# Patch embedding of a vision tower: tokens read by TensorE with a step from eight shifted image copies, K = 128, no alignment on ScalarE

## The chip, the cores and the metric

The kernel runs on one core of one Trainium2 chip. The metric is the device time of one execution in microseconds (us); lower is better.

## What is computed

The input is 64 images of 3 x 224 x 224 numbers in fp32. Each image is cut into 16 x 16 patches, three consecutive patches (in the order channel, patch row, patch column) make one token of 768 numbers, 196 tokens an image, and a matrix W takes them to 192 channels. A masked attention with 12 heads and a mixture of eight experts (top 2, a capacity for each) follow, each with a residual.

```python
def _patchify(x, p):
    B, C, H, W = x.shape
    Hp, Wp = (H // p, W // p)
    xu = x.reshape(B, C, Hp, p, Wp, p).transpose(0, 1, 2, 4, 3, 5)
    num_patches = Hp * Wp
    return xu.reshape(B, num_patches, -1)
...
h = jnp.einsum('bnd,hd->bnh', patches, W) + b
h = h + _L0_attn_ref(_layernorm(h, axis=-1), e, p, ln_w, W_qk, W_o, wte)
h = h + _L0_ffn_ref(_layernorm(h, axis=-1), gate_w, w13, w2, norm_w)
```

An image's 42 x 14 patches of 256 numbers give the 196 tokens of 768. The attention subtracts the mean row of `wte` (50257 x 192) from its values.

## The kernel before

The program is written engine by engine, with semaphores between them: TensorE (PE) does matmuls and transposes, VectorE (DVE), ScalarE (ACT) and GpSimd (POOL) the elementwise work, and SyncE (SP) issues the DMAs. Each engine, and SP's DMA queue, works in program order.

**Stages.** First a start of some 200 us: SP loads the small weights, the token matrix W (PE transposes it into `wtok`), image 0, W_o, and then `wte` in 28 pieces of 1344 KB, which DVE sums (L931) and PE adds up (L495). Then the attention stage: `over_steps` runs 67 steps, t = -1 to 65. The first three and the last six are written out; the steps between run in a loop of 29 turns with two steps each (`Fori`). Last comes the expert stage in chunks of 490 rows.

**One step.** Step t does the heads of image t in 12 slots (s = 0 to 11), ends the work of images t-1 and t-2, and prepares images t+1, t+2 and t+3. On PE the scores of a head are L582, the transposes of the softmax L590, the product with the values L603 to L613, the projection L626. The function `tok` (L564) multiplies tokens and weights: for image t+2 in slots 5 to 11 of step t, and for the same image in slots 0 to 3 of step t+1, by the list TOK_STEPS. DVE adds the bias and copies the result to `hbuf` (L1051) in slot 4, normalizes in slot 7, and PE transposes `xn` in slot 9 (L653). ACT makes the factors `L` of the next head (L809) and the exponentials (L828); DVE makes the low halves of `L` (L979, L982) and of the transposed softmax (L990).

**The tokens.** The row of an image that SP loads lies in `ximg`: 96 partitions hold 16 rows of a patch x 2 shifts of the row by 8 x 3 groups of rows. ACT's `align` (L789) copies it in nine pieces into `xtok`, where the eight numbers q of a half patch row lie side by side, so that a token's three patches stand in the three groups of 32 partitions. `xtok` has two buffers, taken in turn by images. PE then reads 98 tokens with a step of 8 numbers, K = 96, in eight matmuls (q = 0 to 7) for each half of the image, fp32. An fp32 matmul stands as two records in the trace, with a weight load (PEld) each; the tokens are the weights that are loaded, `wtok` streams.

```python
for half in (0, 1):
    src = x[bass.ds(at.t, 1), :, :, 8 * half:8 * half + XCOLS].rearrange("o c h w -> (o c h) w")
    src = src.rearrange("(m g r) w -> g r m w", g=3, r=PATCH)
...
mm = pe.matmul(pACC[0:R, half * E:half * E + E], xtok[:, at.par, R * half:R * half + R, q],
               wtok[:, q, :], start=(q == 0), stop=(q == 7))
```

**The order around the change.** `load_x` (L362) issues the image's DMAs on SP, after a wait until ACT has aligned the image before. Image 1 is loaded in the middle of `wte`. In step t, SP issues the load of image t+3, then, in the steps -1, 0 and 1, a third of the fill of BUF (`empty_slots`, L418: 22, 22 and 20 DMAs of 375 KB), then waits for the result `hout` of image t-2 (slot 11) and stores it (L433). POOL waits at the end of step 1 until the whole fill has landed. ACT aligns image t+3 in slots 3 to 11 of step t.

Of the kernel before, what the change touches and what calls it, by code (L numbers as in the profile page):

```python
# [28 lines left out]
E = 192  # L29
# [24 lines left out]
TOK_STEPS = [3, 2, 2, 2, 1, 1, 1, 1, 1, 1, 1]  # L54
# [3 lines left out]
XCOLS = SIDE - 8  # L58
# [18 lines left out]
def build(nc, x, tok_W, tok_b, ln_w, W_qk, W_o, wte, gate_w, w13, w2, norm_w, out):  # L77
    ctx = ExitStack()
    with ctx:
# [29 lines left out]
        wtok = sb("wtok", [96, 8, E])  # L109
# [10 lines left out]
        raw2 = sb("raw2", [64, 2304])  # L120
        small = sb("small", [12, 6, 256])
# [49 lines left out]
        rows = sb("rows", [R, 2, 5, ROW])  # L171
        zT = sb("zT", [128, 2, 3, CHUNK], F16)
# [35 lines left out]
        x_in = sem("x_in")  # L208
        x_al = sem("x_al")
        tok_done = sem("tok_done")  # L210
# [141 lines left out]
        def _(sp):  # L352
            def load_x(at):

                wait_first(sp, x_al, 9 * at.t)
                for half in (0, 1):
                    src = x[bass.ds(at.t, 1), :, :, 8 * half:8 * half + XCOLS].rearrange("o c h w -> (o c h) w")
                    src = src.rearrange("(m g r) w -> g r m w", g=3, r=PATCH)  # L360
                    for g in range(3):
                        sp.dma_start(X[32 * g + half:32 * g + 32:2, 0:GRID * SIDE].rearrange("p (m w) -> p m w", w=SIDE)[:, :, 0:XCOLS],  # L362
                                     src[g]).then_inc(x_in, 16)
# [34 lines left out]
            sp.wait_ge(pt_done, 17)  # L398
# [6 lines left out]
            for k in range(3, WCHUNKS):  # L405
# [15 lines left out]
            def step(at, nxt, main, prev, prev2):  # L421
                if nxt:
                    a = at.shift(3)
                    if not (isinstance(a.t, int) and a.t >= IMAGES):
                        load_x(a)
# [4 lines left out]
                if prev2:  # L430
# [3 lines left out]
                                 hout[:, a.par]).then_inc(hout_out[a.par], 16)  # L434

# [34 lines left out]
        def _(pe):  # L470
# [13 lines left out]
            for q in range(8):  # L484
# [892 lines left out]
```

## Time and profile before

| | |
|---|---|
| median of 3 runs | 3954.23 us (3953.89 to 3974.33) |
| profiled execution | 3993.67 us, span 3991.8 us |
| busy: PE, DVE, ACT, POOL | 3544.0, 2963.2, 2710.0, 2224.6 us |
| mean granted clock of TensorE | 0.965 |
| matmuls of the patch embedding (L564), busy | 551.6 us |
| alignment on ACT (L789), busy | 367.0 us |

The profiler took one execution, which ran 39.4 us longer than the median. The span runs from the first to the last instruction. "Busy" of PE is no measure of its peak, since matmuls overlap; an engine's idle time costs nothing unless it is the one that is waited for. The granted clock is that of TensorE: 1.00 is 2.4 GHz, and it falls to 1.2 GHz at times, in which a stretch shows a mean between.

### The profile page before, as it was taken

To read this page: it belongs to the slowest core of one execution; us is meant where nothing else is said; L and a number is where in the kernel's file an instruction comes from. 1 tells how busy PE (TensorE), PEld (TensorE's weight loads), DVE (VectorE), ACT (ScalarE), POOL (GpSimd) and SP (SyncE) were. 2 spreads that over 40 slices of the span, in tenths; PEclk is the share of its full clock that TensorE was granted. 3 is DMA by queue.
4 is the path that set the end of the run, shared out by engine and by line. 5 is a ranking of instruction groups with operands and counts; after the bars stand their busy time and mean duration, and the time that the engine had idled before them with its cause. 6 is when DMAs were issued, how large, how long until landed. Compare 5 with 4: busy or idle time off the path is not lost.

```text
span 3991.8 us, 113926 instructions
## 1 busy us (share of the span) xinstructions
PE 3544.0 (89%) x34868; PEld 3031.0 (76%) x34868; DVE 2963.2 (74%) x10928; ACT 2710.0 (68%) x8224; POOL 2224.6 (56%) x4063
## 2 busy tenths in 40 slices
PE   2289999999999999999999999999979999999994
PEld 1188888888888888888888888889856666666663
DVE  6879989898888888888888889889944444444431
ACT  1188888788788788788788778788735545555552
POOL 0046656555556556556556556556646656566664
PEclk9999999999999999999999999999989999999997
DMA  7871211211211211211111211111023333333335
GB/s 231 274 240 35 51 35 37 49 35 36 49 35 39 46 35 36 49 35 41 45 35 38 47 35 43 42 35 39 11 49 60 62 59 60 58 63 60 59 55 122
DMA packets 209003, 245.98 MB, mean 62 GB/s; under 512 B 37897, under 2 KB 188346, under 8 KB 204666
## 3 DMA queue, kind: packets, MB, share of 16 engines
q1 hardware_dynamic: 155258, 195.48, 18.1%
q0 software_dynamic: 53248, 43.84, 7.8%
q8 instruction: 316, 5.18, 0.6%
q14 instruction: 181, 1.48, 0.1%
HBM read 161.21 MB, written 87.61 MB: 62 GB/s over the span
## 4 chain that ended last, share of the span: by engine, by line
PE 35%; DVE 28%; issue 19%; POOL 11%; ACT 3%; SPq 1%; DVEq 1%; DMA 1%; POOLq 1%; ACTq 0%
PE banks L626 7%; POOL SUM L1347 7%; PE banks L582 6%; DVE PT L990 4%; PE banks L564 4%; PE banks L518 4%; DVE L L982 3%; PE banks L721 3%; DVE banks L968 3%; PE banks L590 3%; DVE L L979 3%; PE banks L610 2%; PE banks L603 2%; DVE OT L1152 2%; DVE wpart L931 2%
## 5 line engine op out<-in xcount | busy, mean ns | idle before, releaser
L1260 POOL TENSOR_SCALAR P<-P,rinv,nreg 98x98 f32<-98x98 f32 (+1 forms) x1536 | 795.6, 527 | 846.6 <-DVE rinv L1007 841.2
L1347 POOL DMA_INDIRECT SUM<-stream,desti x320 | 523.6, 1636 | 352.5 <-issue 337.7
L626 PE MATMUL banks<-wo,OT 128*98 128x192 f16 x6912 | 655.8, 251 | 26.6 <-DVE OT L1152 25.5
L828 ACT ACTIVATE P<-banks,nm 98x98 f32<-98x98 f32 (+1 forms) x1536 | 570.4, 377 | 143.7 <-DVE nm L968 140.5
L582 PE MATMUL banks<-XT,L 128*98 128x98 f16 (+1 forms) x7680 | 655.5, 234 | 1.7 <-DVE L L982 1.7
L626 PEld LDWEIGHTS banks<-wo,OT 128*98 128x98 f16 x6912 | 600.3, 127 | 49.6 <-DVE OT L1152 46.3
L809 ACT ACTIVATE L<-xT,q 128x196 f16<-128x196 f32 x1536 | 617.7, 452 | 9.3
L518 PE MATMUL banks<-zT,w13t 128*128 128x490 f16 x2560 | 574.9, 372 | 19.9 <-DVE w2t L953 11.5
L564 PE MATMUL banks<-wtok,X 96*98 96x192 f32 x2048 | 551.6, 379 | 0.7 <-DVE hbuf L1051 0.7
L582 PEld LDWEIGHTS banks<-XT,L 128*98 128x98 f16 x7680 | 540.1, 130 | 3.3 <-DVE L L982 2.3
L1172 DVE TENSOR_TENSOR raw<-banks,raw 128x490 f32<-128x490 f32 x256 | 171.1, 668 | 483.3 <-ACT raw L869 477.1
L816 ACT ACTIVATE PT<-banks 98x294 f16<-98x294 f32 x768 | 310.9, 405 | 246.9 <-PE banks L590 246.5
L968 DVE CUSTOM_DVE_ANT_0 banks<-banks,mask 98x98 f32<-98x98 f32 (+1 forms) x1536 | 437.2, 324 | 4.4 <-issue 0.7
L518 PEld LDWEIGHTS banks<-zT,w13t 128*128 128x128 f16 x2560 | 240.4, 97 | 258.6 <-issue 15.9
L564 PEld LDWEIGHTS banks<-wtok,X 96*98 96x98 f32 x2048 | 431.3, 274 | 1.7 <-issue 1.0
L990 DVE TENSOR_TENSOR PT<-banks,PT 98x294 f16<-98x294 f32 x768 | 356.9, 465 | 90.3 <-ACT PT L816 67.8
L789 ACT ACTIVATE X<-X 32x560 f32<-32x560 f32 (+1 forms) x576 | 367.0, 637 | 80.2 <-PE banks L564 61.3
L590 PE MATMUL banks<-id,P 98*98 98x98 f32 x2304 | 335.5, 255 | 86.8 <-issue 41.2
L982 DVE SCALAR_TENSOR_TENSOR L<-xT,q,L 64x196 f16<-64x196 f32 x768 | 398.3, 519 | 11.1
L979 DVE SCALAR_TENSOR_TENSOR L<-xT,q,L 128x196 f16<-128x196 f32 x768 | 366.2, 477 | 44.6 <-ACT L L809 44.3
L721 PE MATMUL banks<-w2t,X 128*98 128x192 f16 x3840 | 338.3, 247 | 52.9 <-ACT stream L908 51.7
L721 PEld LDWEIGHTS banks<-w2t,X 128*98 128x98 f16 x3840 | 322.0, 124 | 76.5 <-ACT stream L908 62.5
(191 smaller groups left out, 6580.0 us busy)
## 6 DMA issues: line engine op xcount, KB each, us to landing
X<-x SPq DMA_DIRECT2D x384, 189.0 KB, 3.9
stream<-L_attn_wte SPq DMA_DIRECT2D x28, 1344.0 KB, 5.9
BUF<-empty SPq DMA_DIRECT2D x64, 375.2 KB
rows<-BUF SPq DMA_DIRECT2D x64, 375.2 KB
SUM<-hout SPq DMA_DIRECT2D x64, 147.0 KB
out<-SUM SPq DMA_DIRECT2D x8, 1176.0 KB, 17.8
r<-L_ffn_w SPq DMA_DIRECT2D x64, 96.0 KB
SUM<-stream,desti POOLq DMA_INDIRECT x320, 3.4
```

The source lines that it names most:

```text
L518: mm = pe.matmul(o, w13t[:, pe_, w, col:col + 128], zT[:, pc, z, :], start=(n == 0), stop=(n == 4))
L564: mm = pe.matmul(pACC[0:R, half * E:half * E + E], xtok[:, at.par, R * half:R * half + R, q], wtok[:, q, :], start=(q == 0), stop=(q == 7))
L582: mm = pe.matmul(o, Lh[:, lp, s], XT[:, at.par, part, ab, 0:cols], start=(n == 0), stop=(n == 4))
L626: mm = pe.matmul(o, OT[:, p, op, k, R * half:R * half + R], wo[:, wp, 3 * q + k, :], start=(q == 0 and half == 0 and k == 0 and (op, wp) = ...
L721: mm = pe.matmul(o, act[:, pc, ap, k, R * m:R * m + R], w2t[:, pe_, wp, k, :], start=(n == 0 and k == 0 and ap == 0 and wp == 0), stop=(k ...
L809: sc.activation(L[:, h % 3, k, :], xT[:, at.par, ab, :], ACT.Copy, scale=q2[:, ab, h:h + 1]).then_inc(lhi, 1)
L828: sc.activation(P[:, h % 4, cols], banks[0:R, h % 2, cols], ACT.Exp, bias=nm[:, h % 2, half:half + 1], scale=-1.0, accum_out=sums[:, h % 4 ...
L968: top_of = ve.tensor_tensor_reduce(out=o, in0=o, in1=mask[:, R - R * half:TOK], scale=-SC, scalar=3e38, op0=ALU.add, op1=ALU.min, accum_ou ...
L982: ve.scalar_tensor_tensor(out=Lh[64:128, 2, :], in0=xT[64:128, at.par, 1, :], scalar=q2[64:128, 1, h:h + 1], in1=Lh[64:128, 2, :], op0=ALU ...
L990: ve.tensor_tensor(PT[:, (h // 2) % 2, 1, h % 2, :], pT[0:R, 0:3 * R], PT[:, (h // 2) % 2, 0, h % 2, :], ALU.subtract).then_inc(pt_lo, 1)
L1260: po.tensor_scalar(P[:, h % 4, cols], P[:, h % 4, cols], rinv[:, h % 4, half:half + 1], nreg[:, half:half + 1], ALU.mult, ALU.mult).then_i ...
L1347: po.indirect_dma_start(SUM, bass.IndirectOffsetOnAxis(ap=desti[:, pc, m, :], axis=0), yout[:, pc, m, :], None, bounds_check=N + CHUNK - 1 ...
```

## The change

The image is loaded in eight copies, the k-th shifted by 2k columns, into partitions 8r + k (r: the row in a patch). With 16 x 8 = 128 partitions a column of X holds every second number of a half of the patch row, so that two columns (`c % 2`) of three patches (`c // 2`) hold a token: six matmuls with K = 128 for each half image, 12 an image instead of 16, which read X itself with a step of 48 numbers between tokens. ACT's `align` and its buffers go. X has one buffer; its two halves are loaded separately, each after the matmuls that read the same half of the image before. An image is loaded by 16 DMAs of 16 x 21 rows of 210 numbers instead of 6 of 16 x 14 rows of 216. `wtok` is 128 x 6 x 192, by six pairs of transposes instead of eight. `raw2`, `rows` and `zT` share one piece of memory.

```diff
-TOK_STEPS = [3, 2, 2, 2, 1, 1, 1, 1, 1, 1, 1]
+TOK_STEPS = [2, 1, 1, 1, 1, 1, 1, 1, 1, 1, 1]
...
-        wtok = sb("wtok", [96, 8, E])
+        wtok = sb("wtok", [128, 6, E])
...
-        X = sb("X", [128, GRID * SIDE + 2 * 8 * TOK])
-        ximg = X[0:96, 0:GRID * SIDE].rearrange("p (m w) -> p m w", w=SIDE)
-        xtok = X[0:96, GRID * SIDE:].rearrange("p (c n q) -> p c n q", c=2, q=8)
+        X = sb("X", [128, 3 * GRID * SIDE])
+        xblk = X[:].rearrange("p (n j w) -> p n j w", j=3, w=PATCH)
...
             def load_x(at):
-                wait_first(sp, x_al, 9 * at.t)
                 for half in (0, 1):
-                    src = x[bass.ds(at.t, 1), :, :, 8 * half:8 * half + XCOLS].rearrange("o c h w -> (o c h) w")
-                    src = src.rearrange("(m g r) w -> g r m w", g=3, r=PATCH)
-                    for g in range(3):
-                        sp.dma_start(X[32 * g + half:32 * g + 32:2, 0:GRID * SIDE].rearrange("p (m w) -> p m w", w=SIDE)[:, :, 0:XCOLS],
-                                     src[g]).then_inc(x_in, 16)
+                    wait_first(sp, x_used, 2 * (at.t - 1) + half + 1)
+                    m, n = 21 * half, 21
+                    rows_of = x[bass.ds(at.t, 1)].rearrange("o c h w -> (o c h) w")[m * PATCH:(m + n) * PATCH, :]
+                    for k in range(8):
+                        dst = X[k:128:8, m * SIDE:(m + n) * SIDE].rearrange("p (b w) -> p b w", w=SIDE)[:, :, 0:XCOLS]
+                        src = rows_of[:, 2 * k:2 * k + XCOLS].rearrange("(b r) w -> r b w", r=PATCH)
+                        sp.dma_start(dst, src).then_inc(x_in[half], 16)
...
                 load_wte(k)
-                if k == WCHUNKS // 2:
-                    load_x(At(0, 1))
             sp.wait_ge(w_red, WCHUNKS - 2)
...
+            load_x(At(0, 1))
             sp.wait_ge(fill_ready, 1)
...
             def step(at, nxt, main, prev, prev2):
-                if nxt:
-                    a = at.shift(3)
-                    if not (isinstance(a.t, int) and a.t >= IMAGES):
-                        load_x(a)
                 if isinstance(at.t, int) and at.t < 2:
...
                     sp.dma_start(SUM[bass.ds(a.t * TOK, TOK), :].rearrange("(h p) e -> p h e", p=R),
                                  hout[:, a.par]).then_inc(hout_out[a.par], 16)
+                if nxt:
+                    a = at.shift(3)
+                    if not (isinstance(a.t, int) and a.t >= IMAGES):
+                        load_x(a)
...
                 if i == 0:
-                    pe.wait_ge(x_al, 9 * (at.t + 1))
                     wait(pe, h_done, at.t)
...
-                    half, q = n // 8, n % 8
-                    mm = pe.matmul(pACC[0:R, half * E:half * E + E], xtok[:, at.par, R * half:R * half + R, q],
-                                   wtok[:, q, :], start=(q == 0), stop=(q == 7))
-                if i == len(TOK_STEPS) - 1:
-                    mm.then_inc(tok_done, 1)
+                    half, c = n // 6, n % 6
+                    if c == 0:
+                        pe.wait_ge(x_in[half], 128 * (at.t + 1))
+                    mm = pe.matmul(pACC[0:R, half * E:half * E + E], xblk[:, R * half:R * half + R, c // 2, c % 2],
+                                   wtok[:, c, :], start=(c == 0), stop=(c == 5))
+                    if c == 5:
+                        mm.then_inc(x_used, 1)
...
-                    if nxt and s >= 3:
-                        a = at.shift(3)
-                        if not (isinstance(a.t, int) and a.t >= IMAGES):
-                            align(a, s - 3)
```

The order of SP's DMAs at the end of the start and in the steps -1, 0 and 1 (X is the image, BUF the expert stage's rows, `stream` a piece of `wte`). Before:

```order
L369 DMA stream<-L_attn_wte 128x2688 x5
L413 DMA stream<-L_attn_wte 81x192
L362 DMA X<-x 16x14x216 x6
L418 DMA BUF<-empty 98x980 x22
L362 DMA X<-x 16x14x216 x6
L418 DMA BUF<-empty 98x980 x22
L362 DMA X<-x 16x14x216 x6
L418 DMA BUF<-empty 98x980 x20
```

The three loads of X are those of images 2, 3 and 4, each ahead of the fill that the same step issues. Now:

```order
L367 DMA stream<-L_attn_wte 128x2688 x5
L409 DMA stream<-L_attn_wte 81x192
L361 DMA X<-x 16x21x210 x16
L415 DMA BUF<-empty 98x980 x22
L361 DMA X<-x 16x21x210 x16
L415 DMA BUF<-empty 98x980 x22
L361 DMA X<-x 16x21x210 x16
L415 DMA BUF<-empty 98x980 x20
L361 DMA X<-x 16x21x210 x16
```

The first load here is that of image 1, which stood in the middle of `wte` before; those of images 2, 3 and 4 follow, each behind the fill that its step issues.

PE in slots 5 and 6 of step 0, from the token matmuls of slot 5 to those of slot 6 (`banks` are the accumulators). Before:

```order
L564 MATMUL banks<-wtok,X 98x192 x3
L590 MATMUL banks<-id,P 98x98 x3
L603 MATMUL banks<-PT,V 128x392 x3
L605 MATMUL banks<-PT,V 128x2x98 x3
L610 MATMUL banks<-PT,V 128x196 x3
L613 MATMUL banks<-PT,V 128x98 x3
L610 MATMUL banks<-PT,V 128x196 x3
L613 MATMUL banks<-PT,V 128x98 x3
L582 MATMUL banks<-XT,L 98x98 x5
L582 MATMUL banks<-XT,L 98x196 x5
L564 MATMUL banks<-wtok,X 98x192 x2
```

Now:

```order
L562 MATMUL banks<-wtok,X 98x192 x2
L588 MATMUL banks<-id,P 98x98 x3
L601 MATMUL banks<-PT,V 128x392 x3
L603 MATMUL banks<-PT,V 128x2x98 x3
L608 MATMUL banks<-PT,V 128x196 x3
L611 MATMUL banks<-PT,V 128x98 x3
L608 MATMUL banks<-PT,V 128x196 x3
L611 MATMUL banks<-PT,V 128x98 x3
L580 MATMUL banks<-XT,L 98x98 x5
L580 MATMUL banks<-XT,L 98x196 x5
L562 MATMUL banks<-wtok,X 98x192
```

Slots 5 to 8 lose one token matmul each; slots 0 to 3 and 9 to 11 keep theirs. The first of slot 5 and the one of slot 10 now wait for half an image.

## Rows read from the trace of the kernel before

**Rows 1.** The page, section 1: busy us, share of the span, instructions.
```profile
PE 3544.0 (89%) x34868; PEld 3031.0 (76%) x34868; DVE 2963.2 (74%) x10928; ACT 2710.0 (68%) x8224; POOL 2224.6 (56%) x4063
```

**Rows 2.** Busy time by stretch: steps from L653 to L653; last columns clock, DMA, GB/s.
```profile
1455.98:1501.19 45.21, 41.83 (x425) 38.77 (x426) 37.35 (x157) 34.06 (x112) 24.83 (x53) 0.92 0.16 39
1501.19:1541.40 40.21, 38.67 (x426) 35.91 (x426) 37.69 (x157) 34.02 (x112) 24.82 (x53) 1.00 0.18 42
2739.44:2778.43 38.99, 38.25 (x426) 35.88 (x426) 36.81 (x153) 33.40 (x111) 24.87 (x53) 1.00 0.19 44
2778.43:2817.14 38.71, 38.07 (x427) 35.94 (x426) 37.00 (x157) 30.86 (x108) 25.53 (x53) 1.00 0.05 14
2817.14:2855.84 38.70, 35.30 (x410) 32.54 (x408) 36.90 (x157) 28.09 (x103) 25.36 (x53) 1.00 0.05 14
606.10:647.80 41.70, 38.68 (x425) 35.84 (x425) 37.30 (x157) 34.04 (x112) 24.84 (x53) 1.00 0.18 42
```

**Rows 3.** Timeline of SP's queue at the start: start us, us taken to issue.
```profile
4.52 3.93 SPq L362 DMA_DIRECT2D X<-x  x6
...
179.52 3.86 SPq L362 DMA_DIRECT2D X<-x  x6
183.42 27.52 SPq L418 DMA_DIRECT2D BUF<-empty  x22
...
251.39 24.80 SPq L418 DMA_DIRECT2D BUF<-empty  x20
```

**Rows 4.** Timeline of DVE at the start; in brackets idle time before, and releaser.
```profile
19.79 9.21 DVE L931 TENSOR_REDUCE wpart<-stream 128x192 f32<-128x2688 f32 x2 [7.07 <-DMA stream<-L_attn_wte]
...
114.99 0.61 DVE L946 SCALAR_TENSOR_TENSOR w13t<-banks,nwT,w13t 128x128 f16<-128x128 f32 x2 [3.39 <-ACT w13t L769]
```

**Rows 5.** Groups of instructions: count | busy us, mean ns | idle before, releasers.
```profile
L564 PEld LDWEIGHTS banks<-wtok,X 96*98 96x98 f32 x2048 | 431.3, 274 | 1.7 <-issue 1.0
L789 ACT ACTIVATE X<-X 32x560 f32<-32x560 f32 (+1 forms) x576 | 367.0, 637 | 80.2 <-PE banks L564 61.3 <-DMA X<-x 6.4
L690 PEld LDWEIGHTS banks<-gateT,xfT 128*98 128x98 f32 x256 | 46.7, 207 | 4.9 <-ACT xfT L855 2.5
```

**Rows 6.** Who waited for whom: us in total, times, longest.
```profile
ACT X L789 <- PE banks L564: 61.3, 61, 8.2
DVE L L979 <- ACT L L809: 44.3, 63, 6.6
```

**Rows 7.** Timeline of PE, start and first steps; two records make one L564 matmul.
```profile
189.67 8.61 PE L564 MATMUL banks<-wtok,X 96*98 96x192 f32 x32
...
225.54 2.13 PE L564 MATMUL banks<-wtok,X 96*98 96x192 f32 x6
...
264.34 1.34 PE L564 MATMUL banks<-wtok,X 96*98 96x192 f32 x6
...
293.79 0.60 PE L564 MATMUL banks<-wtok,X 96*98 96x192 f32 x2
294.23 0.42 PE L590 MATMUL banks<-id,P 98*98 98x98 f32 x3
...
302.74 1.34 PE L564 MATMUL banks<-wtok,X 96*98 96x192 f32 x6
```

**Rows 8.** Busy time by stretch: X loads (first, third), fill of BUF; columns as rows 2.
```profile
9.00:13.00 4.00, 1.48 (x9) 1.11 (x9) 0.36 (x2) 0.41 (x1) 1.92 (x8) 1.00 1.12 201
...
187.00:213.00 26.00, 20.25 (x98) 18.39 (x99) 9.52 (x28) 11.43 (x27) 5.82 (x14) 0.87 0.87 308
1343.00:1348.00 5.00, 5.00 (x59) 4.71 (x59) 4.81 (x25) 3.20 (x13) 3.53 (x8) 1.00 1.03 212
```

**Rows 9.** Timeline of SP's queue in the loop.
```profile
1512.10 4.58 SPq L362 DMA_DIRECT2D X<-x  x6
```

**Rows 10.** Timeline of PE in the loop, slot 5 of the same step.
```profile
1528.27 1.34 PE L564 MATMUL banks<-wtok,X 96*98 96x192 f32 x6
```

**Rows 11.** DMA issues: count, KB each, median us from issue to landing.
```profile
X<-x SPq DMA_DIRECT2D x384, 189.0 KB, 3.9
```

More of the change, by code:

```diff
@@ L57 @@
 WREST = VOCAB - WCHUNKS * WROWS * 128
-XCOLS = SIDE - 8
+XCOLS = SIDE - 14
 class At:
@@ L168, in build @@
         hout = sb("hout", [R, 2, 2, E])
-        rows = sb("rows", [R, 2, 5, ROW])
-        zT = sb("zT", [128, 2, 3, CHUNK], F16)
+        slots = sb("slots", [128, 10 * ROW + 3 * CHUNK])
+        rows = slots[0:R, 0:10 * ROW].rearrange("p (c r e) -> p c r e", c=2, r=5)
+        zT = slots[:, 10 * ROW:].bitcast(F16).rearrange("p (c a s) -> p c a s", c=2, a=3)
+        raw2 = slots[0:64, 0:2304]
         w13t = sb("w13t", [128, 2, 4, 2 * HID], F16)
@@ L207, in build @@
         empty_out = sem("empty_out")
-        x_in = sem("x_in")
-        x_al = sem("x_al")
-        tok_done = sem("tok_done")
+        x_in = [sem(f"x_in{i}") for i in range(2)]
+        x_used = sem("x_used")
         h_done = sem("h_done")
@@ L397, in _ @@
             load_wte(2)
-            sp.wait_ge(pt_done, 17)
+            sp.wait_ge(pt_done, 13)
             for r, lo, hi in ((raw, 0, 128), (raw2, 128, E)):
@@ L483, in _ @@
             pe.wait_ge(raw2_in, 16)
-            for q in range(8):
+            for q in range(6):
                 if q >= 2:
                     pe.wait_ge(pt_act, 2 + q - 1)
-                bank = banks[0:96, q % 2, 0:E]
-                sel = raw[:, 0:768].rearrange("p (k q) -> p k q", q=8)[:, :, q]
-                sel2 = raw2[:, 0:768].rearrange("p (k q) -> p k q", q=8)[:, :, q]
+                bank = banks[:, q % 2, 0:E]
+                sel = raw[:, 0:768].rearrange("p (j k q) -> p j k q", j=3, q=2)[:, q // 2, :, q % 2]
+                sel2 = raw2[:, 0:768].rearrange("p (j k q) -> p j k q", j=3, q=2)[:, q // 2, :, q % 2]
                 pe.transpose(bank[:, 0:128], sel, id32[:]).then_inc(pt_done, 1)
@@ L501, in _ @@
                     n = 3 * q + k
-                    pe.wait_ge(pt_dve, n) if n >= 2 else pe.wait_ge(pt_act, 10)
+                    pe.wait_ge(pt_dve, n) if n >= 2 else pe.wait_ge(pt_act, 8)
                     bank = banks[:, n % 2, 0:E]
@@ L758, in _ @@
             sc.activation(nwT[:], pT[:, 16:32].rearrange("p (a b) -> p a b", a=2), ACT.Copy, scale=W13S).then_inc(pt_act, 1)
-            for q in range(8):
+            for q in range(6):
                 sc.wait_ge(pt_done, 3 + 2 * q)
-                sc.activation(wtok[:, q, :], banks[0:96, q % 2, 0:E], ACT.Copy).then_inc(pt_act, 1)
+                sc.activation(wtok[:, q, :], banks[:, q % 2, 0:E], ACT.Copy).then_inc(pt_act, 1)
             for n in range(3 * PAIRS):
-                sc.wait_ge(pt_done, 18 + n)
+                sc.wait_ge(pt_done, 14 + n)
                 sc.activation(wo[:, 0, n, :], banks[:, n % 2, 0:E], ACT.Copy, scale=WOS).then_inc(pt_act, 1)
@@ L775, in unit2 @@
                               ACT.Copy, scale=W2S).then_inc(u2_hi, 1)
-            def align(at, n):
-                j, g = n // 3, n % 3
-                lo, hi = -(-(GRID * g - j) // 3), (GRID * g + GRID - 1 - j) // 3 + 1
-                if n == 0:
-                    sc.wait_ge(x_in, 96 * (at.t + 1))
-                    wait(sc, tok_done, at.t - 1)
-                col = PATCH * (3 * lo + j - GRID * g)
-                src = ximg[32 * g:32 * g + 32, :, col:col + 3 * PATCH * (hi - lo - 1) + 8]
-                src = bass.AP(src.tensor, src.offset, [*src.ap[:2], [3 * PATCH, hi - lo], [1, 8]])
-                dst = xtok[32 * j:32 * j + 32, at.par].rearrange("p (m i) q -> p m i q", i=GRID)[:, :, lo:hi, :]
-                sc.activation(dst, src, ACT.Copy).then_inc(x_al, 1)
-            for n in range(9):
-                align(At(0, 0), n)
             for v in range(PER_EXPERT):
@@ L795, in _ @@
                 unit2(v, v % 2, 0, v // 2)
-            for n in range(9):
-                align(At(0, 1), n)
             sc.wait_ge(w_sum, WCHUNKS + 1)
@@ L1046, in step @@
                     if nxt and s == 4:
-                        ve.wait_ge(tok_done, up.t + 1)
+                        ve.wait_ge(x_used, 2 * (up.t + 1))
                         wait(ve, hcopy_done, up.t - 1)
@@ L1249, in _ @@
             po.wait_ge(pt_dve, 1)
-            po.wait_ge(pt_act, 2 + 8 + 3 * PAIRS + 1)
+            po.wait_ge(pt_act, 2 + 6 + 3 * PAIRS + 1)
             def step(at, nxt, main, prev, prev2):
```

5 lines of the change are left out of this document (2 added, 3 removed).

## The prediction, made before the changed kernel was run

> **What bounds the kernel now.** I read the page first: TensorE (PE) is busy 89% of the span, VectorE (DVE) 74%, ScalarE (ACT) 68% [rows 1]. Either of the first two could set the pace of the attention stage, where the changed step sits, so the next view is the busy time of each engine in single steps, a step being the stretch between two starts of the `xn` transposes on PE (L653, once per image) [rows 2]. An undisturbed step of the loop takes 40.21 us, with PE busy 38.67, DVE 37.69 and ACT 34.02. Every second step crosses the loop's branch and takes 45.21 at a mean granted clock of 0.92, or 41.70 at full clock. Then three stretches behind the loop, where the steps are written out, show what the parts are worth: the first has everything and takes 38.99 us; in the second three of the nine alignments on ACT are left, and it takes 38.71; the third has no alignment and lacks the nine patch-embedding matmuls of slots 5 to 8, so PE's busy time falls from 38.07 to 35.30, and it takes 38.70. DVE stays at 36.8 to 37.0 in all three. So **DVE sets the step**; PE work that is taken away comes back as PE idle time, and only ACT's alignment shows in the length. The other place is the start of the kernel: there SyncE's (SP's) DMA queue carries the image, the embedding table and the fill of BUF in one order [rows 3], and DVE starts its first reduction only when the first piece of the table has landed [rows 4].
>
> **The change, part by part.**
>
> *ACT alignment goes.* Nine copies of 637 ns per image, 367 us in all [rows 5]. ACT is not the bound, so most of it is worth nothing; what shows is a wait. At slot 3 ACT waits for PE's last token matmul (61.3 us, 61 times), its L copies come late, and DVE waits for them 44.3 us in 63 waits, 6.6 us of it in one wait at the start: (44.3 - 6.6)/62 = 0.6 us a step [rows 6]. Behind the loop it is 38.99 - 38.71 = 0.28 us [rows 2]. Between these ends I take 0.5 us, nearer to the wait, because it was seen in the loop itself. Over 58 steps that is -29 us (16 to 35). The waits on PE in the alignment are replaced by two waits per image on PE for a half image.
>
> *PE: 12 instead of 16 matmuls an image.* One costs 0.44 us of PE (the one that starts at 293.79 is followed by the next instruction at 294.23) [rows 7], so 4 x 0.44 = 1.76 us a step leave PE. The third stretch behind the loop lost more than that and gained 0.01 us: I count zero, DVE being the cover; the gain's upper end is 1 us a step, if DVE is not the only limit inside the loop. K = 128 instead of 96 changes neither the columns of the weights nor those that stream. The weights are now read with a step of 48 instead of 8 numbers. The row shows 274 ns for a load at a step of 8, against 207 ns for the side-by-side weights of the gate matmul (L690) [rows 5]: a step costs something. Bound below: nothing more, as a step of 8 already separates all numbers; bound above: 67 ns for each further step of 8, five times, a rival below. I take nothing more. By the Trainium skill, page "SBUF — State Buffer", section "SBUF: two separate sides" (the note on cachelines), a 16-byte line holds four fp32 numbers and each access that crosses to a new line pays; by that both steps cross at every number, and the sum stays.
>
> *The image load grows from 1.16 to 4.52 MB.* Before: 6 DMAs of 16 x 14 rows of 864 bytes. Now 16 DMAs of 16 x 21 rows of 840 bytes, in two halves of 2.26 MB. While a load alone is in flight the queue moves 201 to 212 GB/s with the DMA engines' share at 1.03 to 1.12 [rows 8], so they are full and bytes decide: 10.8 us a half, 21.6 an image at 209 GB/s. The fill of BUF moves 308 GB/s [rows 8], my other end (7.3 us a half). I take the first, which is the same load into the same kind of 16 stepped partitions. By the Trainium skill, page "SBUF — State Buffer", section "Door 1: The DMA port swizzle", rate goes with the ports that the partitions reach, some 27.2 GB/s each; sixteen partitions a step of 8 apart reach 8 ports, 218 GB/s by that figure, 10.4 us a half.
>
> *In the loop* the first half's load is issued behind the store of `hout`, where the old load already began by the trace: first issue at 1512.10 [rows 9], and PE's first use of an image in that step at 1528.27 [rows 10]. Issue to landing of one old DMA is 3.9 us [rows 11] for 0.9 us of data, so 3 us of latency: 1512.1 + 3 + 10.8 = 1525.9. That fits by 2.4 us. The second half is freed after slot 3 and needed at slot 10, seven slots or 23 us later: it fits. Queued behind the load on SP is only the next `hout` store, one step later. So nothing is lost, but the margin is thin.
>
> *At the start nothing hides it*, and the order is worse. X is now single, so each half waits for the last image's matmuls, and the load that a step issues stands behind that step's 22 fills of BUF (20 in the third), no longer ahead of them [rows 3].
> 1. The first load, ahead of the table: 22.5 us at 201 GB/s instead of 5.8, +16.7 on the DVE chain, which runs without a break from then on. The second load leaves the middle of the table, where DVE waited 3.39 us [rows 4]. Net +13.3: token matmuls start at 203.0 instead of 189.67 [rows 7].
> 2. Six matmuls at 8.61/16 = 0.54 us free the first half: 206.2. Image 1 then lands at 206.2 + 3 + 10.8 = 220 and 230.8. PE stands in front of its second half; step 0 begins at 232.
> 3. Now 22 fills, 8.45 MB at 308 GB/s, 27.4 us: 258.2. Image 2's first half: 269. PE stands at slot 5 of step 0 until 269.5; before, that matmul came at 225.54 [rows 7]: +44.
> 4. Second half 279.8, fills 307.2, first half of image 3 at 318; PE would want it at 269.5 + (264.34 - 225.54) = 308.3. Slot 5 of step 1 at 318.5 instead of 264.34: +54.
> 5. Second half 328.8, the last 20 fills 353.7. GpSimd (POOL) waits for all fills at the end of step 1, and PE's transposes two slots into step 2 need POOL: they would come at 318.5 + (294.23 - 264.34) = 348.4, and come at 354.9. Slot 5 of step 2 follows 8.5 us behind, at 363.4, and the first half of image 4 is there at 364.5: instead of 302.74, **+62 us** [rows 7].
> Lower end, the same steps at 308 GB/s: +32. Upper end +75, with PE's half clock behind each stop.
>
> **Sum.** +62 - 29 = +33 us. The profiled execution took 3993.67 us (span 3991.8), the median of the runs shown is 3954.23, 39.4 lower; I carry the difference to the median: 3954 + 33 = 3987, say **3988 us**. The granted clock is left as it is: a crossing at full clock takes 41.70 and one with a fall 45.21 [rows 2], so ten crossings more or fewer with a fall would be 35 us; runs of one kernel already differ by 20 us.
>
> **The rivals.**
> - *Loads late in every step* (slower still). If a half takes 14 us instead of 10.8, PE waits about 1 to 2 us at slot 5 of every step: 58 x 1.5 = +87 at most, some 4050 us. For it: the margin of 2.4 us and the traffic of the `hout` store and scatters. Against it: the rate was 212 GB/s in the loop also [rows 8]. 0.12.
> - *Loads run at the rate of the fills*: +32 - 29, 3957 us, no difference. For it: 308 GB/s is possible on the same queue. Against: full engines at 212. 0.10.
> - *The loop gains more than it costs* (the other side). Place: DVE's waits in the loop step, 40.21 - 37.69 = 2.5 us [rows 2]. If ACT, relieved of 5.7 us a step, lets 2 us of them go, 58 x 2 = 116 us against 62: 3900 us. It decides from 82/58 = 1.4 us a step. Against it: behind the loop the same relief gave 0.28. 0.06.
> - *Stepped weights cost by the step*: 5 x 67 ns more on each of 24 loads, 8 us a step, over 500 us in all, 4500 us. For it: 274 against 207 ns. 0.02.
>
> **How the numbers follow.** 0.70 remains for the forecast, its own range 3965 to 4010 (16 to 58 us of gain against 50 to 75 us of cost, and some crossings). Half a per cent is 20 us, about what a measurement can tell here: below 3934 is faster, above 3974 slower. Of the forecast a tenth lies under 3974. Faster 0.06; same 0.10 + 0.07 = 0.17; slower 0.63 + 0.12 + 0.02 = 0.77. The range 3953 to 4045 leaves out the faster rival, half of the late loads and the stepped weights, and the tail of the quick loads.
>
> **What would show it.** Right: slot 5 of step 0 near 270 us, and a PE idle of tens of us before it ended by the image's DMA; undisturbed loop steps of 39.7 us; ACT's share down by 9 points; no wait for X in the loop. Wrong: waits for X each step, a weight load well over 281 ns, or loop steps under 39 us.

## The result, and the profile after

The changed kernel takes **4031.1 us** (median of 4 runs, 4028.57 to 4033.8), the kernel before 3962.7 us beside it (4 runs, 3953.89 to 3974.33): ratio 1.0175, 95% interval 1.0149 to 1.0200. Slower was forecast, at 3988 us in a range of 3953 to 4045. The time lies in the range, but the loss is 68 us and not the 33 of the sum. The profiled execution took 4032.41 us (span 4030.6), as long as the others.

The page of the changed kernel, section 1 (before: [rows 1]):

```profile
PE 3449.0 (86%) x34352; PEld 2919.6 (72%) x34352; DVE 2956.6 (73%) x10928; ACT 2343.6 (58%) x7646; POOL 2241.0 (56%) x4063
```

ACT's share is down by ten points, PE's by three, DVE's has stayed: every engine works less and the kernel takes longer. The timeline of SP's queue in the changed kernel's start (start us, us taken to issue; before: [rows 3]):

```profile
4.51 19.16 SPq L361 DMA_DIRECT2D X<-x  x16
...
221.67 20.89 SPq L415 DMA_DIRECT2D BUF<-empty  x22
242.60 27.53 SPq L361 DMA_DIRECT2D X<-x  x16
270.18 21.24 SPq L415 DMA_DIRECT2D BUF<-empty  x22
291.46 27.24 SPq L361 DMA_DIRECT2D X<-x  x16
318.74 17.74 SPq L415 DMA_DIRECT2D BUF<-empty  x20
```

And its PE timeline, the rows with the longest stops (in brackets idle time before, and releaser; before: [rows 7]):

```profile
220.09 3.49 PE L562 MATMUL banks<-wtok,X 128*98 128x192 f32 x10 [12.71 <-DMA X<-x]
...
231.70 1.60 PE L562 MATMUL banks<-wtok,X 128*98 128x192 f32 x4 [6.83 <-DMA X<-x]
...
268.82 1.57 PE L562 MATMUL banks<-wtok,X 128*98 128x192 f32 x4 [25.21 <-DMA X<-x]
...
317.24 1.57 PE L562 MATMUL banks<-wtok,X 128*98 128x192 f32 x4 [11.39 <-DMA X<-x]
...
352.00 0.73 PE L588 MATMUL banks<-id,P 98*98 98x98 f32 x3 [6.65 <-POOL P L1236]
```

The first two are the halves of image 1, for which the single X has no room earlier; then two halves stand behind fills, and at last POOL waits for the fill's end and PE for POOL. The prediction had these five places at 220, 232, 269.5, 318.5 and 354.9 us.

Steps from one start of the `xn` transposes (L651) to the next, busy time by stretch (us, busy PE, PEld, DVE, ACT, POOL, then clock, DMA share, GB/s; before: [rows 2]): a crossing of the loop's branch, an undisturbed step, a crossing, and two steps behind the loop.

```profile
1096.37:1140.18 43.81, 38.69 (x418) 35.41 (x418) 37.34 (x157) 28.29 (x102) 24.96 (x53) 0.96 0.63 116
1140.18:1179.46 39.28, 36.88 (x418) 34.05 (x418) 37.51 (x157) 28.41 (x102) 25.23 (x53) 1.00 0.71 129
1179.46:1226.04 46.58, 41.66 (x418) 38.11 (x418) 37.44 (x157) 28.28 (x102) 25.03 (x53) 0.89 0.60 109
2783.10:2821.45 38.35, 36.80 (x418) 34.04 (x418) 36.81 (x153) 28.23 (x102) 25.00 (x53) 1.00 0.72 131
2821.45:2860.05 38.60, 36.79 (x420) 34.05 (x418) 36.88 (x157) 28.18 (x103) 25.36 (x53) 1.00 0.73 131
```

An undisturbed step has gained 0.93 us (40.21 to 39.28). A crossing has not: the mean of the 28 is 45.2 us here and 44.9 in the profiled execution of before, though everything else in it became shorter. The groups and the waits of the changed kernel (before: [rows 5, 6]):

```profile
L562 PEld LDWEIGHTS banks<-wtok,X 128*98 128x98 f32 x1536 | 314.4, 254 | 58.8 <-issue 50.0 <-DMA X<-x 8.0
L955 DVE SCALAR_TENSOR_TENSOR L<-xT,q,L 128x196 f16<-128x196 f32 x768 | 359.1, 468 | 0.2
...
PE banks L562 <- DMA X<-x: 56.5, 5, 25.2
```

The stepped weight load costs 254 ns, less than before. DVE's wait for ACT's L is gone (44.3 us before, 0.2 us of idle time now). PE waits for X five times in all, at the start: no load is late in the loop.

### The profile page after: what moved, and what is told of

Its sections match the earlier page's. It is cut to its first block, busy times and chain, and to the rows that moved or that the text cites. A ratio compares the mean times of both kernels' runs of the same rounds, so it can differ in the third digit from the quotient of the medians.

```text
span 4030.6 us, 114025 instructions
## 1 busy us (share of the span) xinstructions
PE 3449.0 (86%) x34352; PEld 2919.6 (72%) x34352; DVE 2956.6 (73%) x10928; ACT 2343.6 (58%) x7646; POOL 2241.0 (56%) x4063
## 3 DMA queue, kind: packets, MB, share of 16 engines
q8 instruction: 316, 5.18, 0.6%
## 4 chain that ended last, share of the span: by engine, by line
PE 34%; DVE 26%; issue 17%; POOL 12%; SPq 4%; ACT 3%; DMA 1%; POOLq 1%; DVEq 1%; ACTq 0%
POOL SUM L1323 7%; PE banks L624 6%; PE banks L580 5%; DVE L L958 4%; PE banks L515 4%; DVE PT L966 3%; PE banks L562 3%; PE banks L719 3%; PE banks L588 3%; PE banks L608 3%; DVE banks L944 3%; PE banks L601 3%; SPq L361 2%; DVE L L955 2%; DVE wpart L907 2%
## 5 line engine op out<-in xcount | busy, mean ns | idle before, releaser
L1236 POOL TENSOR_SCALAR P<-P,rinv,nreg 98x98 f32<-98x98 f32 (+1 forms) x1536 | 814.4, 538 | 871.3 <-DVE rinv L983 854.4
L515 PE MATMUL banks<-slots,w13t 128*128 128x490 f16 x2560 | 572.9, 371 | 19.3 <-DVE w2t L929 11.6
L796 ACT ACTIVATE PT<-banks 98x294 f16<-98x294 f32 x768 | 319.0, 415 | 433.2 <-PE banks L588 422.7
L562 PE MATMUL banks<-wtok,X 128*98 128x192 f32 x1536 | 435.8, 375 | 56.5 <-DMA X<-x 56.5
L515 PEld LDWEIGHTS banks<-slots,w13t 128*128 128x128 f16 x2560 | 239.9, 97 | 257.3 <-issue 13.8
L958 DVE SCALAR_TENSOR_TENSOR L<-xT,q,L 64x196 f16<-64x196 f32 x768 | 406.8, 530 | 11.0
L588 PEld LDWEIGHTS banks<-id,P 98*98 98x98 f32 x2304 | 236.2, 132 | 169.8 <-issue 132.4
L562 PEld LDWEIGHTS banks<-wtok,X 128*98 128x98 f32 x1536 | 314.4, 254 | 58.8 <-issue 50.0
```

What stands on the lines that cost most here:

```text
L515: mm = pe.matmul(o, w13t[:, pe_, w, col:col + 128], zT[:, pc, z, :], start=(n == 0), stop=(n == 4))
L562: mm = pe.matmul(pACC[0:R, half * E:half * E + E], xblk[:, R * half:R * half + R, c // 2, c % 2], wtok[:, c, :], start=(c == 0), stop=(c = ...
L588: mm = pe.transpose(pT[0:R, R * k:R * k + R], P[:, h % 4, R * k:R * k + R], id32[0:R, 0:R])
L958: ve.scalar_tensor_tensor(out=Lh[64:128, 2, :], in0=xT[64:128, at.par, 1, :], scalar=q2[64:128, 1, h:h + 1], in1=Lh[64:128, 2, :], op0=ALU ...
L1236: po.tensor_scalar(P[:, h % 4, cols], P[:, h % 4, cols], rinv[:, h % 4, half:half + 1], nreg[:, half:half + 1], ALU.mult, ALU.mult).then_i ...
```

## The experiments

### The time of before follows its clock

Before any change was tried, the old kernel was run again, unchanged.

> The kernel before, unchanged, to see how its time goes with its clock. Theory (the clock): its executions spread over some 20 to 40 us as before, and the time follows the mean granted clock: about 0.965 at 3990 us, as in the profiled execution before, and 0.970 or more at 3955 us. Rival (the profiled execution was an odd one, or profiling costs time): the clock is the same within 0.002 in all executions, whatever their time.

Measured: 3960.89 us (12 executions). They run from 3939.47 us at a mean granted clock of 0.978 to 3986.11 at 0.966, in between nearly in the same order (3951.7 at 0.975, 3964.33 at 0.972). All four of the changed kernel lie at 0.956 to 0.958. So the profiled execution on which the prediction was built (3993.67 us, 0.965) lay above the whole spread of the old kernel, while the changed one always pays. One row each for the loop, from image 3's `xn` transposes to image 60's: the old kernel in the profile of this run, and the changed one (columns as above).

```profile
313.73:2701.87 2388.14, 2251.18 (x24226) 2088.39 (x24226) 2136.52 (x8891) 1937.44 (x6326) 1415.02 (x2965) 0.98 0.17 41
```

```profile
378.87:2783.07 2404.20, 2198.73 (x23769) 2019.53 (x23770) 2132.63 (x8891) 1615.48 (x5814) 1432.13 (x2965) 0.96 0.66 120
```

This splits the difference of the two spans (4030.6 - 3949.9 = 80.7 us): 378.87 - 313.73 = 65 at the start, 2404.20 - 2388.14 = 16 in the loop where -29 was forecast, nothing behind it. The 29 undisturbed steps give 29 x 0.91 = 26 us back; the 28 crossings, 43.7 us each on average there and 45.2 here, cost 42 (28 x 1.5). **The crossings are the missing loss.** Their length at full clock is not it: 41.8 to 42.5 us there (13 crossings) and 41.9 here (the only one). The clock falls to 1.2 GHz in 15 crossings there and in 27 here, and such a crossing takes 3 us more on average (45.1 and 45.3 us).

### Fewer crossings

```diff
-            with eng.Fori(1, last - 1) as j:
-                for par in (0, 1):
-                    step(At(j, par), True, True, True, True)
+            with eng.Fori(0, 14) as i:
+                for k in range(4):
+                    step(At(2 * i + 1 + k // 2, k % 2), True, True, True, True)
+            for par in (0, 1):
+                step(At(last - 2, par), True, True, True, True)
```

> The changed kernel with four steps instead of two in a turn of the attention loop (14 turns, the last two steps behind it), so 13 crossings instead of 28. Theory (a crossing costs by the branch and the fetch behind it): steps that no longer cross take 39.3 us, and 15 times 45.2 - 39.3 = 5.9 us go: some 88 us, 3930 to 3960 us. Rival (every second step is long because GpSimd's four scatters stand there, wherever the branch is): the steps that no longer cross still take 43 us or more, and less than 30 us go.

Measured: 3935.1 us, 96 us less than the changed kernel and faster than the old one (ratio 0.9929, 0.9905 to 0.9952). Two steps within a turn and one that crosses:

```profile
419.06:458.22 39.16, 37.02 (x417) 34.09 (x417) 37.25 (x155) 28.38 (x102) 25.02 (x53) 1.00 0.70 129
458.22:497.40 39.18, 36.84 (x417) 34.04 (x417) 37.35 (x159) 28.23 (x102) 24.99 (x53) 1.00 0.70 129
497.40:544.40 47.00, 41.59 (x418) 37.99 (x418) 37.87 (x159) 28.59 (x103) 25.43 (x53) 0.89 0.59 109
```

The first of them stood at a crossing before and has lost its length with the branch. POOL has its four scatters, and the division behind them that the next rows name as releaser, in every step; in the first two of these steps they cost nothing.

### The place of PE's loop in the fetched pieces

Instructions come in packets of 16 KB on the queue q8, 316 of them in either kernel's execution (5.18 MB). In the changed kernel one packet starts 6.8 to 7.8 us behind the start of the `xn` transposes at every one of the 28 crossings, and the next, at the branch, at 8.1 to 8.8 us. Before, the branch's packet stands at the same place, and the one ahead of it at 1.1 to 4.2 us, mostly 3.7. The DMA view of the stretch from 6.00 to 8.05 us behind the transposes, changed kernel (queue: packets, MB, share):

```profile
q8 instruction: 1, 0.02, 2.9%
```

and from 3 to 5 us behind them in the kernel before (the execution of the first experiment):

```profile
q8 instruction: 1, 0.02, 4.4%
```

PE's first instructions behind the branch, in a middle one of the 28 crossings, before and changed:

```profile
535.34 0.46 PE L590 MATMUL banks<-id,P 98*98 98x98 f32 x3 [2.18 <-issue]
```

```profile
1191.06 0.72 PE L588 MATMUL banks<-id,P 98*98 98x98 f32 x3 [2.65 <-POOL P L1236]
```

The releaser is inferred. This transpose belongs to head 8, whose softmax POOL had divided ahead of its scatters; nothing else that it waits for ends late. The division that the second row names is the next head's, and in the old kernel the same transpose starts at 535.34 us, before that division ends (535.08 + 0.43 us):

```profile
535.08 0.43 POOL L1260 TENSOR_SCALAR P<-P,rinv,nreg 98x98 f32<-98x98 f32 x1
```

So PE does not wait for POOL here. By the Trainium skill, page "Runtime: NRT & Kernel Launch", section "Instruction fetch mechanics", instructions are fetched in blocks of 16 KiB, 256 instructions, one after the other, and a taken branch whose target is outside the two blocks at hand waits for a DMA fetch. The packets here have that size (5.18 MB in 316), and since they move when PE's program alone is moved, below, they are PE's. Four kernels move PE's program by added instructions outside the work that matters; for the first (the others: 66 in the old kernel, 128):

```diff
+            for _ in range(64):
+                pe.transpose(pT[0:8, 64:72], id32[0:8, 0:8], id32[0:8, 0:8])
             pe.wait_ge(wo_in, 64)
```

> The changed kernel with 64 transposes of 8 x 8 more in PE's program before the token weights' use, which shifts the place of PE's loop in its program by 64 pairs of instructions; the start may be some 4 us longer. Theory (at a crossing PE waits for its instructions, and how long depends on where the loop's end and head lie in the pieces that are fetched; the profile of the change shows a fetch at 7.0 us and one at 8.2 us behind the xn transposes, that of before one at 3.7 and one at 8.2 to 8.7): the fetch at 7.0 us moves to some 4 us, PE's stop at the crossing is 2.0 to 2.4 us instead of 2.3 to 3.2, the clock falls at 24 or fewer of the 28 crossings instead of 27, and the time is 3990 to 4020 us. Rivals (PE waits for GpSimd behind its four scatters, or the image loads slow the fetches): the stop stays at 2.3 to 3.2 us and the time at 4026 to 4036 us.

> The changed kernel with 128 transposes more ahead of PE's loop instead of 64. If instructions are fetched in pieces of 16 KB and a transpose is two instructions of 64 bytes (an estimate from the packets of 16384 bytes and the nine of them in a turn of some 1800 PE instructions and their waits), this moves the program by one whole piece, and the loop lies in the pieces as in the changed kernel. Theory (the place in the pieces decides, not the added transposes): the fetch is at 7 to 8 us again, PE's stop 2.3 to 3.2 us, and the time 4030 to 4048 us (up to 8 us for the transposes at the start). Rival (any added instructions shorten the stop): the stop stays at 1.9 to 2.5 us and the time at 4005 to 4025 us.

> The kernel before with 66 transposes of 8 x 8 more in PE's program ahead of the loop, and nothing else: the image loads, the alignment and the 16 matmuls are as before. Theory (the fetch that is near the branch makes PE's stop longer): the fetch at 3.1 to 3.7 us behind the xn transposes moves to 7 or 8 us, PE's stop at the crossing is 2.3 to 3.2 us instead of 1.9 to 2.5, the clock falls at 24 or more of the 28 crossings, and the time is 3980 to 4005 us. Rival (the larger image loads make the stop longer, or the shift of the changed kernel helped by chance): the stop stays at 1.9 to 2.5 us and the time at 3945 to 3975 us.

The fourth makes the first matmul of each half image three times, 16 an image again. Two expectations stand for it, the first for a single execution.

```diff
-                    mm = pe.matmul(pACC[0:R, half * E:half * E + E], xblk[:, R * half:R * half + R, c // 2, c % 2],
-                                   wtok[:, c, :], start=(c == 0), stop=(c == 5))
+                    for again in ((1, 1, 0) if c == 0 else (0,)):
+                        mm = pe.matmul(pACC[0:R, half * E:half * E + E], xblk[:, R * half:R * half + R, c // 2, c % 2],
+                                       wtok[:, c, :], start=(c == 0), stop=(c == 5 or bool(again)))
```

> The changed kernel with the first matmul of each half image made three times, so that PE has 16 token matmuls an image again. Read in the profile: the undisturbed steps. Theory (DVE sets the step, the gain is ACT's): they stay at 39.2 to 39.5 us. Rival (the gain is PE's): they go to 40 us or more.

> The changed kernel with 16 token matmuls an image again, as in the run before that was looked at once, now timed. Theory (four useless matmuls an image bring the fetch back to 3 to 4 us and PE's stop to 2.0 to 2.6, and so take some 30 us off, though PE does more): 3992 to 4012 us, faster than the changed kernel outside the intervals. Rival (the one time was luck of the clock): 4022 to 4036 us.

Measured, with the start of the packet ahead of the branch's, the middle one of PE's 28 stops and the mean length of the 28 crossings, all read from the profiled executions (falls: crossings in which the granted clock falls to 1.2 GHz):

| kernel | packet ahead of the branch's, us | PE's stop, us | falls | crossing, us | time, us (beside before) |
|---|---|---|---|---|---|
| before (again) | 1.1 to 4.2 | 2.2 | 15 | 43.7 | 3960.89 |
| before (first profile) | 1.0 to 4.1 | 2.3 | 23 | 44.9 | 3993.67 (one execution) |
| before, shift 66 | 6.9 to 7.6 | 2.7 | 22 | 45.2 | 4002.01 (3968.13) |
| changed | 6.8 to 7.8 | 2.6 | 27 | 45.2 | 4031.1 (3962.7) |
| changed, shift 64 | 0.9 to 3.7 | 2.2 | 20 | 44.5 | 4019.91 (3959.85) |
| changed, shift 128 | 6.8 to 7.3 | 2.7 | 25 | 44.9 | 4032.22 (3975.14) |
| changed, 16 matmuls | 3.1 to 4.2 | 2.4 | 22 | 44.1 | 4009.9 (3975.14) |

The stop follows the place of the fetch in every row, not the loads or the matmuls. The stop of the old kernel when shifted, and of the changed one when shifted by 64 and by 128:

```profile
617.93 0.46 PE L592 MATMUL banks<-id,P 98*98 98x98 f32 x3 [2.74 <-POOL P L1262]
```

```profile
515.20 0.72 PE L590 MATMUL banks<-id,P 98*98 98x98 f32 x3 [2.19 <-issue]
```

```profile
2199.41 0.72 PE L590 MATMUL banks<-id,P 98*98 98x98 f32 x3 [2.65 <-POOL P L1238]
```

The shift alone slows the old kernel by 34 us (ratio 1.0084, 1.0050 to 1.0117; up to 3 of them are the added transposes at the start; its crossings without a fall take 42.7 us on average, unshifted 42.0, which is 18 of the 34 over 28 crossings), and four useless matmuls an image make the changed one 21 us faster (ratio to before 1.0102, 1.0072 to 1.0132, where it was 1.0175; the single execution took 4001.39 us). The control with a whole piece has the changed kernel's time again. One expectation missed: the shifted old kernel's clock falls at 22 crossings, not at 24 or more. The shift by 64 gave back only 11 us by the median, with six executions from 4011.28 to 4036.86 (clock 0.961 to 0.953), at the edge of what was expected. Its trace shows that the stop at the branch is not all that a place costs: in all 8 of its crossings at full clock PE stops a second time, for 0.8 to 1.2 us, between the two halves of one head's scores, where it waits for no semaphore:

```profile
770.84 0.62 PE L582 MATMUL banks<-XT,L 128*98 128x196 f16 x5 [0.77 <-issue]
```

These crossings take 42.3 to 42.9 us, against 41.9 to 42.3 at full clock in the changed kernel and in the one shifted by 128, where this stop is missing. Whether a fetch is behind it was not tried. The stop at the branch follows the place; how many falls of the clock follow from a stop varies between executions (15 and 23 in the two of the old kernel).

### Without any crossing

```diff
-            with eng.Fori(1, last - 1) as j:
+            for j in range(1, last - 1):
                 for par in (0, 1):
                     step(At(j, par), True, True, True, True)
```

> The kernel before with the attention loop written out (58 steps, no branch). Theory: the 28 crossings, 43.7 us each where a step that doesn't cross takes 40.2, lose 3.5 us each, 98 us: 3845 to 3880 us, all steps of the former loop at 40.2. Rival (instructions cannot be fetched as fast in a straight line, or the scatters' step is long anyway): less than 40 us go.

> The changed kernel with the attention loop written out. Theory (without crossings the change is worth its undisturbed steps and its start alone): 58 x 0.93 = 54 us less and 62 us more than the kernel before written out, so within 15 us of it: 3855 to 3885 us, steps at 39.2 to 39.3. Rival (the changed kernel's larger loads cost time at the crossings whatever the program's layout): 30 us or more above the kernel before written out.

Measured: before, written out, 3800.82 us (3799.66 to 3802.09); changed, written out, 3832.0 us (3829.83 to 3837.78). The difference is **31.2 us, and the sum of the prediction was 33**. The former loop in both, same stretch as above:

```profile
311.35:2547.76 2236.41, 2179.66 (x24227) 2047.70 (x24225) 2106.42 (x8893) 1929.42 (x6328) 1442.23 (x2965) 1.00 0.19 43
```

```profile
379.56:2586.72 2207.16, 2104.22 (x23770) 1940.51 (x23770) 2109.79 (x8894) 1608.97 (x5815) 1453.47 (x2965) 1.00 0.72 131
```

At full clock and without a branch the loop gains 2236.41 - 2207.16 = 29 us, as forecast (-29), and the start loses 379.56 - 311.35 = 68 (+62); these two executions lie 38 us apart. The expectation for the changed kernel missed: the two were to come within 15 us of each other, with a step's gain of 0.93 us, and written out the gain is 39.22 - 38.73 = 0.49. The 31 us are what its rival had named, but the rival's mechanism, larger loads at the crossings, has no crossing here to act on. Both absolute times were expected higher: the steps that never crossed are shorter too, 39.22 instead of 40.2 us before and 38.73 instead of 39.28 now. What in the loop costs these steps (the waits go from registers to constants) was not tried by itself.

### Where the loop's gain comes from

The nine copies back on ACT, into an unused tile, without and with the wait that the alignment had (the second diff is on top of the first):

```diff
+                    if nxt and s >= 3:
+                        sc.activation(stream[96:128].rearrange("p a b -> p (a b)")[:, 8064 - 560 * (s - 2):8064 - 560 * (s - 3)], stream[96:128].rearrange("p a b -> p (a b)")[:, 2000:2560], ACT.Copy)
...
+                    if nxt and s == 3:
+                        sc.wait_ge(x_used, 2 * (at.shift(1).t + 1))
```

> The changed kernel with nine copies of 32 x 560 fp32 per step put back on ACT where the alignment stood, into a tile that is unused there. Read in the profile, not by the time: the undisturbed steps. Theory (the loop's gain of 0.9 us comes from ACT): they go from 39.27 to 40.0 us or more, and DVE waits for ACT's L again. Rival (it comes from PE's four matmuls): they stay at 39.2 to 39.5 us.

> The changed kernel with the nine copies per step on ACT as in the run before, and ahead of the first of them, in slot 3, a wait of ACT on PE's last token matmul of the next image, where the alignment had its wait. Read in the profile: the undisturbed steps. Theory (the loop's gain comes from the wait in ACT's order, neither from the copies nor from the matmuls): they go from 39.27 to 39.9 to 40.3 us. Rival (something else, such as the place of X's traffic, gives the gain): they stay at 39.2 to 39.5 us.

Measured (one execution each), an undisturbed step with the copies, then with the wait too:

```profile
457.00:496.31 39.31, 36.88 (x418) 34.05 (x418) 37.57 (x157) 34.61 (x112) 25.32 (x53) 1.00 0.69 129
```

```profile
1155.26:1195.13 39.87, 37.01 (x418) 34.04 (x418) 37.53 (x157) 34.49 (x112) 25.18 (x53) 1.00 0.70 127
```

and the waits of the second kernel, with those of [rows 6] back:

```profile
ACT stream L820 <- PE banks L562: 55.4, 63, 5.4
...
DVE L L959 <- ACT L L789: 41.9, 65, 1.3
```

With six microseconds more work in each step ACT costs nothing (39.31 us against 39.28, 4030.55 us in the one run). The wait brings DVE's wait for L back and 0.56 us a step, just short of the 39.9 that was expected; the run took 4074.05 us, 43.5 more, of which 29 x 0.56 = 16 lie in undisturbed steps and most of the rest in crossings. These grew from 45.0 to 45.9 us on average, and at full clock from 41.8 to 42.0 us (4 crossings) to 42.6 to 42.9 (3): in these two executions the wait is worth at least as much in a crossing as elsewhere. PE's four matmuls are worth nothing either: with 16 an image the undisturbed steps take 39.27 us. Of the 0.93 us that the looped kernel gained, 0.56 are the wait; the other 0.37 stay unexplained.

### The start

First order tried: image 0 in pieces between the table's, 25 fills there too, and behind the first half of image 2 another 30.

```diff
+                    if isinstance(at.t, int) and at.t == -1:
+                        load_x(a, (0,))
+                        empty_slots(WCHUNKS - 3, CHUNKS - 9)
+                        load_x(a, (1,))
+                        empty_slots(CHUNKS - 9, CHUNKS)
```

> The changed kernel with the start's transfers in another order: image 0 is loaded in pieces between the table's pieces, 25 of the 64 fills of BUF are issued between the table's pieces and the rest behind each half of image 2's load, so that no half of an image stands behind fills. Theory (the start costs what the profile of the change shows): PE's stops of 25.2, 11.4 and 6.7 us in steps 0 to 2 go, the start of the xn transposes of image 3 comes 50 to 65 us earlier than 378.9, and the time is 3966 to 3981 us; the loop's steps stay at 39.3 and about 45.2 us. Rival (the stops at the start are cover for other work, which then stops PE instead): less than 15 us earlier, 4016 to 4031 us.

Measured: 4011.69 us (ratio to before 1.0109, 1.0080 to 1.0138), image 3's `xn` transposes at 353.0 us. The old stops behind fills were gone, those at the two halves of image 1 were still there (11.91 and 6.67 us), and a new one, longer than any, stood at the second half of image 2, behind the 30 fills:

```profile
280.04 0.96 PE L567 MATMUL banks<-wtok,X 128*98 128x192 f32 x2 [30.22 <-DMA X<-x]
```

A miss of the experiment's design that shows the mechanism once more. With the fills in smaller parts (20 beside the table's pieces, one DMA of image 0 beside each of 16 of them):

```diff
+                        for half in (0, 1):
+                            load_x(a, (half,))
+                            n = (14, 11, 7, CHUNKS)[2 * (at.t + 1) + half]
+                            n = min(n, CHUNKS - filled[0])
+                            empty_slots(filled[0], filled[0] + n)
+                            filled[0] += n
```

> The start's transfers in a third order: image 0 in 16 pieces, one beside each of 16 pieces of the table; 20 fills beside other pieces of the table; then the first half of image 2, 14 fills, its second half, 11 fills, the first half of image 3, 7 fills, its second half, 12 fills. So at most 14 fills stand ahead of a half image, where the run before this one had 30 and PE stopped for 30.2 us. Theory (PE's stops at the start are halves that wait behind fills): no stop of over 8 us between 205 and 380 us, image 3's xn transposes at 312 to 330 us instead of 378.9, time 3965 to 3985 us. Rival (the start's transfers fill the queue in any order): the stops stay in sum over 25 us and the time over 4000 us.

Measured: 3991.58 us, 40 us less than the changed kernel but over the 3965 to 3985 that were expected; image 3's transposes at 343.2 us, not 312 to 330. Two stops of over 8 us are left, where none was expected, the first half of image 1 and one behind fills:

```profile
208.17 3.49 PE L572 MATMUL banks<-wtok,X 128*98 128x192 f32 x10 [12.07 <-DMA X<-x]
...
258.57 0.96 PE L572 MATMUL banks<-wtok,X 128*98 128x192 f32 x2 [11.85 <-DMA X<-x]
```

Between 225 and 290 us the DMA engines' share is 0.99 to 1.01 there, so in this stretch another order has little left to give. Both savings together:

> The changed kernel with the attention loop written out and the start's third order of transfers. Theory (the two savings add): 36 to 40 us under the changed kernel written out, 3815 to 3850 us, and under the kernel before written out by 20 to 40 us. Rival (the start's gain was returned inside the loop): within 10 us of the changed kernel written out.

Measured: **3790.99 us** (3785.19 to 3793.18), 41 us under the changed kernel written out, 10 us under the old one written out (20 to 40 were expected: written out, the old one gained more than was thought) and 4.5% under the kernel before (ratio 0.9550, 0.9526 to 0.9575). It is the fastest version here.

## Why the prediction was right and wrong

- *The start, +62 us*: right. The forecast places of PE's stops (220, 232, 269.5, 318.5 and 354.9 us) came at 220.09, 231.70, 268.82, 317.24 and 352.00, and image 3's transposes 62.9 us later than in the profile that the sum was made against (378.87 against 315.96). The rate for X was a little under the 201 to 212 GB/s that were taken (193 GB/s in the first load, from 8 to 22 us, and 188 in the second, from 209.5 to 219 us), far from the 308 of the fills; the rival with 308 falls.
- *The loop, -29 us*: right as a mechanism and, without crossings, in size. The 0.5 us came from a wait that ends, not from ACT's 367 us of work, and the copies put back without the wait cost nothing. In the looped kernel undisturbed steps gained more (0.93), of which the wait is 0.56.
- *PE's matmuls at zero, stepped weights at nothing more*: right. 16 matmuls an image leave the step at 39.27 us; a load takes 254 ns, so a step of 48 numbers is no dearer than one of 8, and the rival of 4500 us falls, with its bound of 67 ns a step.
- *Loads late in every step*: fell. PE waited for X five times in the whole execution, all at the start; the time landed near this rival's 4050 us for another reason.
- **The step that failed**: "The granted clock is left as it is", and with it "I carry the difference to the median". The 28 crossings were taken to cost in the changed kernel what they cost before, less the 0.5 us of every step. That 0.5 us was not the fault, since the wait, put back, lengthened the crossings too. But four matmuls an image less (x425 to x418 matmul records in a step) and a shorter start moved PE's loop against the pieces that are fetched, the stop grew from about 2.2 to 2.6 us, and the clock fell at nearly every crossing (27 of 28, against 15 and 23 in the two profiles of before). That is 34 us in the old kernel when it is moved to the same place (4002.01 and 3968.13), about the 35 us between the forecast and the measured loss. Against the old kernel at this place the change costs 29 us (4031.1 - 4002.01; 36 by the two ratios to before, 1.0175 and 1.0084), near the sum of 33. Inside the changed kernel the two places are 22 us apart (4032.22 and 4009.9), and the shift by 64 gave 11, so the exact size stays open. The prediction named the price (ten crossings are 35 us) and did not ask what sets the number of falls. (Its crossing at full clock, 41.70 us, was cut short: from start to start it is 41.78.)
- The profiled execution of before ran above its median because of the same falls. Profile against profile the difference was 38.8 us, near the sum, by a coincidence: the old kernel's execution happened to pay what the changed one always pays.

## What to carry to other kernels

Treat a loop's branch as a place with a price of its own: a step that crossed it was 3.5 to 6 us longer on average, by a stop of PE for its instructions and the half clock behind it, and what the change saved in a crossing was lost there again. An edit that changes the number of instructions moves the loop against the fetched pieces, and a shift by useless instructions tells that apart from the edit's own effect; writing the loop out removed the crossings (four steps a turn, half of them) and was worth more than the change itself. When a queue carries work with a deadline and bulk without one, count the bulk that stands ahead of each deadline: 22 fills ahead of a half image were 25 us of PE, 30 fills were 30.

## What the hardware showed that was not expected

- The place of a loop in the program is worth almost 1% of this kernel: 66 transposes of 8 x 8, run once ahead of the loop, cost the old kernel 34 us, and four useless matmuls in each step made the changed one 21 us faster.
- In the profiles of the table a crossing takes 41.8 to 42.8 us in the old kernel and 41.5 to 42.9 in the changed one when the clock holds (a step that does not cross 40.2 and 39.3), and 42.8 to 48.6 when the clock falls, for up to 13.7 us at 1.2 GHz.
- PE can stop for 0.8 to 1.2 us between two halves of one head's scores with no semaphore to wait for, shortly behind a branch (the shift by 64).
- Writing the loop out also shortened the steps that never crossed, by 0.98 us in the old kernel and 0.55 in the changed one; the cause was not tried.
